# Flamingo block on eight cores: tile 0 of the FFN in column halves, key weights applied to the context once, wide ones products among the key folds

### What does this kernel compute?

```python
def layernorm(x):                      # over the last axis, eps 1e-5
    return (x - mean(x)) / sqrt(var(x) + 1e-5)

# layer 0: causal cross-attention, then a gated FFN with ternary weights and rounded activations
K, V, Q = ctx @ WK, ctx @ WV, layernorm(x) @ WQ
x = x + tanh(g_xattn[0]) * (softmax(Q @ K.T / sqrt(128) + causal) @ V)

def act_quant(x):
    s = 127.0 / clip(max(abs(x), -1), 1e-5);  return clip(round(x * s), -128, 127) / s
def weight_quant(w):
    s = 1.0 / clip(mean(abs(w)), 1e-5);       return clip(round(w * s), -1, 1) / s
def bitlinear(x, w): return act_quant(x) @ weight_quant(w).T
h = layernorm(x)
x = x + tanh(g_ffn[0]) * bitlinear(silu(bitlinear(h, w_gate)) * bitlinear(h, w_up), w_down)   # 128 -> 512 -> 128

# layer 1: cross-attention without a mask, then product-key experts
q1 = layernorm(x) @ Wq;  key, value = split(ctx @ Wkv)
x = x + tanh(g_xattn[1]) * (softmax(q1 @ key.T / sqrt(128)) @ value)

xn = x * rsqrt(mean(x * x) + 1e-5) * norm_w
q = (xn @ wq).reshape(T, 8, 2, 128)             # 8 heads, two halves
sim = einsum('thpd,hkpd->pthk', q, keys)        # 32 keys for each half
# for each head: the 16 best of the 32 x 32 sums s1[i] + s2[j], with their experts
hidden = gelu(xn . expert_down[idx]) * relu(score)
x = x + tanh(g_ffn[1]) * sum(hidden * expert_up[idx])
```

### What was edited?

- TensorE's `keep_busy` is new: products of ones with 512 columns instead of 128. Some stand between the key folds; several `keep_warm` runs are shorter or gone.
- Layer 1's attention applies the folded query and key weights to the context, once for both tiles (`project_keys`, `kvT`), early and outside the chain; a tile's scores are then its transposed `xs` times `kvT`. `project_tile` with its product and copy for each tile is gone.
- Tile 0 of the FFN runs in halves of 256 columns in `silu_of`, `gated`, `rounded`, `turn_hidden`, the copy after it and `contract`.
- ScalarE loads the table of Exp before the third ternary copy, and copies tile 1's exponentials and probabilities after tile 0's scores; VectorE's order changes, with the two `pick_lo` products and tile 1's attention residual later, and tile 0's contraction earlier.

```diff
--- before.py
+++ after.py
@@ -108,6 +108,7 @@
         slots = {2: work[:], 3: ring[0][:], 4: work[:], 5: ring[1][:], 6: ring[0][:], 7: work[:],
                  13: ring[0][:], 14: ring[1][:], 15: work[:]}
         projected = [summed[:, 0, :], ring[0][:, 0:P]]
+        contraction = [ring[1][:, 0:P], ring[0][:, 2 * P:3 * P]]
         sums = [summed, work.rearrange("p (c t) -> p c t", t=P)]
 
 
@@ -165,6 +166,7 @@
         xhatT = sb("xhatT", [P, SEQ])
         xsT = sb("xsT", [P, 2, SEQ])
         kqT = sb("kqT", [P, SEQ])
+        kvT = sb("kvT", [P, SEQ])
         v = sb("v", [P, 2, T, P])
         nmax = sb("nmax", [P, T])
         nmax_scaled = sb("nmax_scaled", [P, T])
@@ -204,7 +206,7 @@
         top_half = sb("top_half", [P, T, HEADS])
         near2 = sb("near2", [P, T, HEADS, 2])
         theta = sb("theta", [P, T, HEADS])
-        warm_in = sb("warm_in", [P, P], BF16)
+        warm_in = sb("warm_in", [P, 4 * P], BF16)
         weight = sb("weight", [P, UNITS, NE])
         mask = sb("mask", [P, len(MASKED), NE], U32)
         minus_theta = sb("minus_theta", [P, T, HEADS])
@@ -428,8 +430,14 @@
             def keep_warm(times, to):
 
                 for _ in range(times):
-                    mm(to, warm_in[:], warm_in[:], start=True, stop=True, skip_group_check=True)
-
+                    mm(to, warm_in[:, 0:P], warm_in[:, 0:P], start=True, stop=True, skip_group_check=True)
+
+            def keep_busy(times, to):
+
+                for _ in range(times):
+                    mm(to, warm_in[:, 0:P], warm_in[:], start=True, stop=True, skip_group_check=True)
+
+            spare_half = flat(summed[:, 4:8, :])
             spare_sum = summed[:, 7, :]
             spare_value = ring[1][:, 512:512 + P]
             spare_fold = bank[0][:, 384:512]
@@ -437,7 +445,8 @@
             def fold(layer):
 
                 pe.wait_ge(w_inT_ready, layer + 1)
-                mm(ring[1][:, layer * P:(layer + 1) * P], w_inT[:, 2 * layer, :], w_inT[:, 2 * layer + 1, :],
+                a, b = ((0, 1), (3, 2))[layer]
+                mm(ring[1][:, layer * P:(layer + 1) * P], w_inT[:, a, :], w_inT[:, b, :],
                    start=True, stop=True).then_inc(w_qk_mm, 1)
 
             def values(layer, w):
@@ -463,12 +472,11 @@
                 pe.wait_ge(xhatT_ready, 1)
                 mm(ring[0][:, 512:512 + SEQ], w_qk[:, 0, :], xhatT[:], start=True, stop=True).then_inc(kq_mm, 1)
 
-            def project_tile(t):
+            def project_keys():
 
                 pe.wait_ge(w_qk_ready, 2)
-                pe.wait_ge(xsT_ready, t + 1)
-                mm(ring[0][:, t * 512 + P:t * 512 + 2 * P], w_qk[:, 1, :], xsT[:, 0, t * P:(t + 1) * P],
-                   start=True, stop=True).then_inc(kq_mm, 1)
+                pe.wait_ge(ternT_ready, 1)
+                mm(ring[0][:, 0:SEQ], w_qk[:, 1, :], ctxT[:], start=True, stop=True).then_inc(kq_mm, 1)
 
             def scores(q):
                 pe.wait_ge(kqT_ready, 1)
@@ -477,8 +485,9 @@
                 mm(scored[0][q][:, q * P:n], identb[:], causal[:], start=False, stop=True).then_inc(scores_mm, 1)
 
             def scores_tile(q):
-                pe.wait_ge(kqT_ready, q + 2)
-                mm(scored[1][q][:, 0:SEQ], kqT[:, q * P:(q + 1) * P], ctxT[:], start=True, stop=True).then_inc(scores_mm, 1)
+                pe.wait_ge(kqT_ready, 2)
+                pe.wait_ge(xsT_ready, q + 1)
+                mm(scored[1][q][:, 0:SEQ], xsT[:, 0, q * P:(q + 1) * P], kvT[:], start=True, stop=True).then_inc(scores_mm, 1)
 
             def turn_probs(layer, q):
 
@@ -526,21 +535,24 @@
                     mm(ring[t][:, i * INNER:(i + 1) * INNER], hqT[:, t * P:(t + 1) * P], ffn_ternT[:, i, :],
                        start=True, stop=True).then_inc(done, 1)
 
-            def turn_hidden(t):
-
-                pe.wait_ge(hh_rounded, t + 1)
-                for c in range(IC):
-                    last = turn(ring[0][:, t * 512 + c * P:t * 512 + (c + 1) * P], hh[:, t, c * P:(c + 1) * P],
-                                ident[:])
+            def turn_hidden(t, part):
+
+                chunks = range(part * IC // 2, (part + 1) * IC // 2) if t == 0 else range(IC)
+                pe.wait_ge(hh_rounded, part + 1 if t == 0 else 3)
+                at = 0 if t == 0 and part == 0 else 512
+                for i, c in enumerate(chunks):
+                    last = turn(ring[0][:, at + i * P:at + (i + 1) * P], hh[:, t, c * P:(c + 1) * P], ident[:])
                 last.then_inc(hh_turned, 1)
 
-            def contract(t):
-                pe.wait_ge(silu_ready, T)
-                pe.wait_ge(hhT_ready, t + 1)
-                for c in range(IC):
-                    last = mm(ring[1][:, t * 512:t * 512 + P], hhT[:, t, c, :],
+            def contract(t, part):
+                chunks = range(part * IC // 2, (part + 1) * IC // 2) if t == 0 else range(IC)
+                pe.wait_ge(silu_ready, 3)
+                pe.wait_ge(hhT_ready, part + 1 if t == 0 else 3)
+                for c in chunks:
+                    last = mm(contraction[t], hhT[:, t, c, :],
                               ffn_ternT[:, 2, c * P:(c + 1) * P], start=(c == 0), stop=(c == IC - 1))
-                last.then_inc(down_mm, 1)
+                if chunks[-1] == IC - 1:
+                    last.then_inc(down_mm, 1)
 
             def turn_down(j):
 
@@ -604,13 +616,12 @@
                 last = turn(bank[1][:, i * P:(i + 1) * P], keys_in[:, i // 2, i % 2, :], ident[:])
             last.then_inc(keys_turned, 1)
             pe.wait_ge(v_ready, 2)
-            keep_warm(6, spare_value)
+            project_keys()
             turn_wq(0, flat(summed[:]))
-            pe.wait_ge(w_qk_ready, 2)
             turn_wq(1, ring[1][:])
             pe.wait_ge(abs_summed, 3)
             pe.wait_ge(ternT_ready, 2)
-            mm(ring[0][:, 0:1], ones[:], w_abs[:, 2:3], start=True, stop=True).then_inc(abs_mm, 1)
+            mm(ring[0][:, 512:513], ones[:], w_abs[:, 2:3], start=True, stop=True).then_inc(abs_mm, 1)
             keep_warm(6, spare_fold)
 
             pe.wait_ge(hq_rounded, T)
@@ -622,41 +633,46 @@
             keep_warm(12, bank[1][:, 0:P])
             pe.wait_ge(hqT_ready, 1)
             pe.wait_ge(w_mean_ready, 2)
+            pe.wait_ge(kqT_ready, 2)
             gate_and_up(0)
             pe.wait_ge(wqT_ready, 2)
             gate_and_up(1)
             fold_keys(0)
             fold_keys(1)
             turn_ternary(bank[1], 2)
+            keep_busy(2, spare_half)
             fold_keys(2)
+            fold_keys(3)
+            keep_busy(2, spare_half)
             turn_down(0)
-            turn_down(1)
-            turn_hidden(0)
-            for j in range(3, 6):
-                fold_keys(j)
+            turn_hidden(0, 0)
+            turn_hidden(0, 1)
+            keep_busy(1, spare_half)
+            fold_keys(4)
             pe.wait_ge(ternT_ready, 3)
-            contract(0)
-            keep_warm(6, spare_fold)
-            turn_hidden(1)
+            contract(0, 0)
+            contract(0, 1)
+            keep_busy(1, spare_half)
+            fold_keys(5)
             turn_xs(0, 0)
             fold_keys(6)
-            project_tile(0)
-            contract(1)
+            keep_busy(1, spare_half)
+            scores_tile(0)
             fold_keys(7)
-            scores_tile(0)
-            turn_xs(0, 1)
+            turn_hidden(1, 0)
             pe.wait_ge(w_folded_ready, 1)
             mm(ring[1][:, 512:512 + SIMW], centre[:], w_folded[:], start=True, stop=True).then_inc(w_sim_mm, 1)
-            project_tile(1)
-            pe.wait_ge(downT_ready, 2)
+            contract(1, 0)
+            pe.wait_ge(downT_ready, 1)
             turn_probs(1, 0)
+            turn_down(1)
+            turn_xs(0, 1)
+            attend(1, 0)
             scores_tile(1)
-            attend(1, 0)
-            keep_warm(10, spare_fold)
+            keep_warm(3, spare_fold)
             turn_xs(1, 0)
-            turn_probs(1, 1)
             pe.wait_ge(w_sim_ready, 1)
-            keep_warm(5, spare_fold)
+            keep_warm(8, spare_fold)
             pe.wait_ge(xsT_ready, T + 1)
             def less(t, part, ready, done):
 
@@ -740,8 +756,10 @@
             for j in range(2):
                 mm(first_sim[:, j], xsT[:, 1, 0:P], w_sim[:, j * SIMW // 2:(j + 1) * SIMW // 2], start=True,
                    stop=True).then_inc(sim_mm, 1)
+            pe.wait_ge(downT_ready, 2)
+            turn_probs(1, 1)
+            less(0, sim_hm[:, 0, :, 0, :], sim_hi_ready, rest_mm)
             attend(1, 1)
-            less(0, sim_hm[:, 0, :, 0, :], sim_hi_ready, rest_mm)
             keep_warm(8, spare_sum)
             turn_xs(1, 1)
             turn_xn(0)
@@ -828,9 +846,9 @@
                 act.wait_ge(kq_mm, 1)
                 cp(kqT[:], ring[0][:, 512:512 + SEQ]).then_inc(kqT_ready, 1)
 
-            def project_tile(t):
-                act.wait_ge(kq_mm, t + 2)
```

(112 more changed lines are left out.)

### Where does the old version spend its time?

How to read it: one execution, slowest core, us unless ns; L and a number is a source line. 1 busy time by engine, 2 the same in 40 slices (tenths; PEclk the granted TensorE clock), 3 DMA queues, 4 the chain that set the end, 5 groups by cost and what they waited for, 6 DMA issues and landing times.

```text
span 76.5 us, 1957 instructions; the slowest of 8 cores (75.8 to 76.5 us)
## 1 busy us (share of the span) xinstructions
PE 67.0 (88%) x531; PEld 54.9 (72%) x531; DVE 59.5 (78%) x278; ACT 42.5 (56%) x80; POOL 34.6 (45%) x50
## 2 busy tenths in 40 slices
PE   1998999989896988998699899979999878999970
PEld 1987778878695976477558667627947767999960
DVE  1373366888887887664789979999999889999930
ACT  0704356699579835536699997959989170000000
POOL 4525600015000003201878999599999999200000
DMA  0756799996000000000000000000000000000001
GB/s 0 207 133 158 227 239 185 354 312 183 4 4 0 0 0 9 0 0 4 0 0 0 4 9 4 0 0 0 0 0 0 0 9 0 0 4 0 18 16 34
DMA packets 5408, 4.05 MB, mean 53 GB/s; under 512 B 277, under 2 KB 5014, under 8 KB 5398
## 3 DMA queue, kind: packets, MB, share of 16 engines
q1 hardware_dynamic: 5110, 3.80, 18.0%
q10 hardware_dynamic: 288, 0.13, 0.6%
HBM read 3.80 MB, written 0.13 MB: 51 GB/s over the span
## 4 chain that ended last, share of the span: by engine, by line
PE 37%; issue 16%; DVE 14%; POOL 12%; ACT 10%; DMA 6%; DVEq 1%; ACTq 1%; POOLq 0%
PE work L709 8%; DMA w_in<-in_L_xattn_WQ 6%; POOL weight L378 6%; POOL weight L398 4%; PE summed L723 3%; PE ring L723 3%; DVE top L1314 2%; DVE hh L1229 2%; ACT sim_hm L802 2%; ACT sim L802 2%; DVE gw L1387 2%; PE summed L431 2%; ACT splitT L802 1%; PE ring L649 1%; POOL cand L362 1%
## 5 line engine op out<-in xcount | busy, mean ns | idle before, releaser
L378 POOL TENSOR_TENSOR weight<-sim 128x1024 f32<-128x1024 f32 (+1 forms) x8 | 13.4, 1697 | 0.0
L329 POOL TENSOR_TENSOR rstd<-var_eps,mhalf 128x1 f32<-128x1 f32 x4 | 2.3, 572 | 16.5 <-DVE var_eps L1086 12.8
L709 PE MATMUL summed<-ident,weight 128*128 128x128 f32 x64 | 7.8, 273 | 0.5 <-POOL weight L398 0.5
L431 PE MATMUL summed<-warm_in 128*128 128x128 bf16 x63 | 6.8, 278 | 1.6 <-DVE warm_in L1042 1.6
L709 PEld LDWEIGHTS summed<-ident,weight 128*128 128x128 f32 x64 | 7.1, 141 | 1.3 <-issue 0.9
L709 PE MATMUL work<-ident,weight 128*128 128x128 f32 x64 | 7.3, 273 | 0.1
L431 PEld LDWEIGHTS summed<-warm_in 128*128 128x128 bf16 x63 | 6.0, 130 | 1.9 <-issue 1.6
L709 PEld LDWEIGHTS work<-ident,weight 128*128 128x128 f32 x64 | 7.0, 141 | 0.3 <-issue 0.3
L398 POOL TENSOR_TENSOR weight<-weight,mask 128x1024 uint32<-128x1024 uint32 x3 | 7.1, 2364 | 0.0
L1378 DVE SCALAR_TENSOR_TENSOR weight<-ring,theta,weight 128x1024 f32<-128x1024 f32 x5 | 6.3, 1279 | 0.2 <-ACT weight L802 0.2
L806 ACT ACT_TABLE_LOAD x4 | 5.1, 1283 | 2.2 <-DVE warm_in L1042 2.1
(11 more groups left out here) (227 smaller groups left out, 168.9 us busy)
## 6 DMA issues: line engine op xcount, KB each, us to landing
wq_in<-in_L_ffn_wq SPq DMA_DIRECT2D x2, 512.0 KB, 8.9
down_in<-in_L_ffn_expert_down SPq DMA_DIRECT2D x1, 512.0 KB, 10.9
up<-in_L_ffn_expert_up SPq DMA_DIRECT2D x1, 512.0 KB, 11.4
ffn_in<-in_L_ffn_w_gate SPq DMA_DIRECT2D x1, 256.0 KB, 5.2
ffn_in<-in_L_ffn_w_up SPq DMA_DIRECT2D x1, 256.0 KB, 6.8
ffn_in<-in_L_ffn_w_down SPq DMA_DIRECT2D x1, 256.0 KB, 5.3
keys_in<-in_L_ffn_keys SPq DMA_DIRECT2D x1, 256.0 KB, 6.4
xin<-in_x SPq DMA_DIRECT2D x1, 128.0 KB, 2.8
```

The costliest lines, as they stand in the source:

```text
L329: tt(rstd[:, t:t + 1], var_eps[:, t:t + 1], mhalf[:, t:t + 1], ALU.pow).then_inc(rstd_ready, 1)
L378: return tt(weight[:, u, a * NK:b * NK].rearrange("p (i j) -> p i j", j=NK), half[:, 0, a:b].unsqueeze(2).broadcast_to([P, b - a, NK]), ha ...
L431: mm(to, warm_in[:], warm_in[:], start=True, stop=True, skip_group_check=True)
L709: last = mm(sums[t][:, c, :], weight[:, u, c * P:(c + 1) * P], ident[:], start=(at == 0 and c % 4 == 0), stop=(at == HEADS - 1 and c % 4 = ...
```

### How long did it take before?

| | us |
|---|---|
| measured time, median of 3 (lowest, highest) | 79.25 (78.93, 80.55) |
| the profiled execution's own time | 78.01 |
| span of its slowest core (of the fastest) | 76.5 (75.8) |
| TensorE matmul busy | 67.0 (88% of the span) |
| VectorE busy | 59.5 (78%) |
| ScalarE busy | 42.5 (56%) |
| GpSimd busy | 34.6 (45%) |

### What was expected?

No single engine bounds it: a serial chain from 21 to 37 us, then ScalarE's back-to-back evacuations. Early gains against tile 1's later order leave 1.2 us delay, half counted: 79.25 plus 0.6, predicted 79.8 us, range 77.9 to 81.1.

### What happened to the run time?

Change in run time: +2.3%.

| | before | after |
|---|---|---|
| measured time, median of 4 (lowest, highest), us | 79.83 (78.93, 80.55) | 80.94 (79.75, 81.39) |
| the profiled execution's own time, us | 78.01 | 79.75 |
| span of its slowest core (of the fastest), us | 76.5 (75.8) | 78.2 (76.9) |

The ratio of after to before is 1.023, with a 95% interval of 1.014 to 1.032: the change makes the kernel 2.3% slower, about 1.8 us; whether by more than 2% the interval leaves open. In three of the four executions of the changed kernel one to three cores had a mean granted clock of 0.978 or 0.979 and took 1.2 to 2.3 us longer than the others, so its median stands above the profiled execution, whose cores all had 0.999 or 1.000.

What follows compares the result with a forecast made beforehand.

Steps and rivals of the forecast that it cites:

- The change wins early; the first scores come 0.9 us sooner: FFN to attention: earlier rounding and contraction, one product and copy fewer; first scores reach ScalarE about 0.9 us before 36.22.
- Tile 0's sum: End of tile 0's FFN: put at 26.2 us instead of 27.27.
- The scaled maximum: Tile 0's attention: one product and one copy fewer per tile bring it some 2 us forward.
- Tile 1's transposed copy comes 4.3 us behind the first scores, 1.2 us late: ScalarE, after tile 1's residual: 4.3 us behind first scores instead of 2.1, at about 39.9 instead of 38.70.
- As more may have been gained early, I count half of it: ScalarE's later evacuations: of the 1.2 us delay half is counted, 79.25 plus 0.6 us.
- thinner products of ones let the clock drop: Around the second attention: clock drops for a stretch, with the full 1.2 us 81.1 us; slower by over 2%: 0.22.
- The later rounding of tile 1: Tile 1's FFN: its rounding slips by about 1 us, a payment against tile 0's early gains.

### Why was the prediction wrong in size: a delay that arrives whole was counted by half, and a later start not at all?

The main cause of the measured slowdown (ratio 1.023, about 1.8 us) is that tile 1's exponential and its attention residual stand behind tile 0's first scores. Put alone into the kernel before, that order made it 1.9 us slower (ratio 1.0242); undone alone in the changed kernel, it took the ratio from 1.0233 to 1.0115, 0.9 us. The rest is two costs of about 0.4 us each that the prediction did not have: the first product of ones waits for a longer fill, and tile 0's silu starts late on ScalarE. With order and fill undone, the silu in one piece and two more instructions on ScalarE, the changed parts ran level with the kernel before (1.0005, interval 0.9986 to 1.0023); what `kvT`, the halves and the early table load each gain or cost was not separated.

Distances below are from the start of VectorE's copy of `hqT`, the input of the FFN's gate products, as cores start at different times.

- **"The change wins early; the first scores come 0.9 us sooner": right in direction, too large.** Tile 0's sum was put at 26.2 us and came at 27.34 (27.27 before); its distance is 0.40 us shorter (7.02 instead of 7.42), where 1.07 was forecast. The scaled maximum is 1.4 us sooner instead of 2, the first scores 0.6 us (15.77 instead of 16.37). Most of what is missing is the silu, 0.45 us late, ahead of everything in the FFN.
- **"Tile 1's transposed copy comes 4.3 us behind the first scores, 1.2 us late": right in the result, in part by luck.** The copy came 1.28 us later. The prediction let its distance to the first scores grow by 2.2 us (from 2.1 to 4.3, by its count) and took off 0.9 us of gain. Between the starts of the two rows it grew by 1.88 us (2.48 to 4.36), and the gain was 0.60 us. Two errors of 0.3 us cancel.
- **"As more may have been gained early, I count half of it": the step that failed.** The first pair copy is 1.27 us later, just as the transposed copy is 1.28. Between the two ScalarE goes from one evacuation to the next, 5.84 us before and 5.83 after, and gives nothing back. VectorE receives it as a wait ahead of its selects: 1.7 us in the changed kernel, 0.3 before, 0.2 with tile 1's order put back. The full 1.2 us would have given 80.5 us from 79.25, a ratio of 1.015 against the 1.023 measured; most of what is then still missing lies ahead of the copy of `hqT`, in the start told next.
- **What the sum had no term for: the start.** The tile of ones grew from 128 to 512 columns, and TensorE's first product waits for its fill: 0.48 instead of 0.17 us, the product at 2.02 instead of 1.63. That one line in the kernel before cost 0.4 us (ratio 1.0051). The Trainium skill, VectorE: DVE Perf Modes, section on zero memsets, says that a memset takes one cycle for each element whatever the type. The trace agrees as to the type: 128 columns take 0.17 us in f32 and in bf16, and four times the bf16 columns took 0.31 us longer.
- **And the silu's place.** The new wait and copy of `kvT` move tile 0's silu from the 58th to the 60th instruction of ScalarE's recorded stream, where it starts 0.37 us after its wait has ended instead of 0.05. Two instructions in an idle stretch did the same to the kernel before (ratio 1.0056), and two more took it away from the changed parts (1.0059 to 1.0005). This cost is inside the 1.28 us of the transposed copy, not on top of it.
- **The rival, "thinner products of ones let the clock drop": seen, but not the main cause.** In the changed kernel some cores had a mean clock of 0.978 or 0.979 in three of four executions. The slowdown is there with the clock at its upper level: the profiled executions, with every mean clock at 0.999 or 1.000, took 79.75 and 78.01 us, a ratio of 1.022, and the trace's 1.28 us are from them. Such a core appears in 9 of 16 executions of the kernels with the changed order of products on TensorE and in 3 of 60 of those with the order of before, so the change may favour it; what triggers it stays open. Where in the changed kernel the clock falls was not seen, since its profiled execution kept it; with the wide products narrowed it was at half from 29 to 32 us on one core.

The later rounding of tile 1, which the prediction counted as a payment, is made up for by what the new order gains at tile 0: with the whole old order the ratio was 1.0112, with only the exponential and the residual put back 1.0115. In the latter the first scores come 0.3 us sooner than in the kernel before (16.08 instead of 16.37), and the kernel is slower all the same. The early gain counts where tile 1 hangs on tile 0's scores: with the late order alone tile 1's copy is 1.74 us later, in the changed kernel, whose scores come 0.46 us sooner than there, 1.28.

From the start of the copy of `hqT` to the end of the span the eight cores of one execution differ by less than 0.2 us, so this distance, median of the cores, gives the parts free of the start:

| kernel | us |
|---|---|
| before | 56.64 |
| before, 512 columns of ones filled first | 56.63 |
| before, two more ScalarE instructions (late silu) | 56.98 |
| before, with tile 1's late order | 58.37 |
| changed | 57.93 |
| changed, tile 1's exponential and residual put back | 57.01 |
| changed, whole order put back | 57.17 |
| the same, 128 columns filled first, silu in one piece | 57.02 |
| the same, and two more ScalarE instructions | 56.66 |

Of the 1.29 us behind `hqT`, tile 1's order is 0.92 and what is left 0.37, as much as the late silu costs the kernel before (0.34) or its removal gives back (0.36). The fill costs nothing here: its 0.4 us lie ahead of `hqT`.

By ratios the parts are: order 0.0121 (1.0233 to 1.0112), fill and the silu in one piece 0.0053 (1.0112 to 1.0059), the silu's place 0.0054 (1.0059 to 1.0005), in all 0.0228 of 0.0233. The first of the three carries the interval of the changed kernel's own ratio, 1.014 to 1.032.

### What carries over to other kernels?

When one tile is put ahead of the other, follow the tile that waits: the gain at the first tile counted only up to the point where an engine meets both, and the loss at the second arrived whole, because the engine behind it ran without gaps. A delay at the head of a gapless chain is not to be halved for being uncertain. Look at what a helper's wider tile does to its own fill, as the first instruction that waits for it may head the kernel; and read each engine's start behind its wait, since two instructions more in an idle stretch moved a kernel by half a per cent.

### What did the runs show of the hardware that was not expected?

- ScalarE's 60th recorded instruction started 0.36 to 0.38 us after the wait ahead of it had ended in all seven kernels in which it is tile 0's silu, of 256 or of 512 columns, with or without the changed parts. In the kernel before, the 60th is tile 1's silu, which waits for tile 0's silu anyway, so it hides nearly all: the two silus take 1.44 us together, against 1.27 where they stand at 60 and 62 or at 62 and 64. The Trainium skill, Runtime: NRT & Kernel Launch, section on instruction fetch mechanics, says that each engine's instructions are fetched in blocks ahead of their execution and that this is mostly hidden. No run here ties the late start to a fetch, and what makes that place slow stays open.
- TensorE's mean granted clock fell (0.955 to 0.979) on one to four cores, a different set in each execution, with the others beside them at 0.998 to 1.000, in kernels whose calls on TensorE are the same on all eight. In the one trace that shows it the clock was at its lower level from 29 to 32 us.
